# Gate and up tiles over four PSUM banks, silu in place in the ring, and down projection token tiles moved

## The chip, the cores and the metric

The kernel runs on one core of a Trainium2 chip. The metric is the device time of one launch in microseconds (us), which handles all eight batches. Lower is better.

## What is computed

For each of 8 batches an image of 256 tokens goes through an attention-free mixing layer (exponentials of keys, weighted by exponentials of a local bias matrix), an output projection, the residual and a layer norm; 128 text tokens are gathered from an embedding table and scaled. The 384 tokens of width 256 then pass 16-head self-attention of head size 16 with relative embeddings (window 4), and a mixture of 8 experts:

```python
h = _L0_tok_ref(x, ...)
h = concatenate([h, _L0_txt_ref(x_txt, W_E)], axis=1)
h = h + _L0_attn_ref(_layernorm(h), Wq, bq, ..., emb_rel_k, emb_rel_v)
h = h + _L0_ffn_ref(_layernorm(h), Wg, Wu, Wd, Wr, temperature)

# the experts: 8 of them, inner width 256, all of them computed for all tokens
gate = einsum('btd,edi->beti', x, Wg)
up = einsum('btd,edi->beti', x, Wu)
e_out = einsum('beti,eid->betd', silu(gate) * up, Wd)
out = einsum('bte,betd->btd', routing_weights(x), e_out)
```

## The kernel before

Each engine has its own instruction stream, and all of them walk one list of steps that `schedule` writes out by hand. The kernel runs the attention of batch b and, woven into it, the experts of batch b-1. The first batch runs without experts, batches 1 to 7 with those of the batch before (a loop of six and one more), and a tail does the experts of the last batch alone. So seven periods carry the woven form.

A period goes, in order: the residual of batch b-1 and its router, with the mixing layer of batch b (mix_in, mix_sums, mix_out, mix_norm); the second norm (norm_stats, norm_scale, turn_norm); the projections (project_qk, project_rel, project_v); a first pass of 24 items that computes score maxima (`maxima`), with `negate` twice to turn them over; a second pass of 24 items (`attend`) that computes scores, adds the band of relative logits, and takes exponentials, with `values` products behind; then the output transposes and projection (turn_outputs, turn_attn, turn_weights, rel_values).

Two kinds of expert work are put between these steps by strings. "h" is one half of a hidden tile's work (a whole gate or a whole up tile, six matmuls); "g" is half of that, and lets VectorE's product follow at once; "p" is one token tile of a down projection (two matmuls in the program, four in the trace). There are 16 hidden tiles (two for each of 8 experts), each with a gate and an up tile, and 24 token tiles of down projections (three for each expert, `down(e, i)`).

A gate tile is accumulated in PSUM bank 6 (G) and an up tile in bank 7 (U). ScalarE applies silu (L1162) from G into one SBUF tile, `silu`. VectorE multiplies it by U (L1471) into one of six ring slots `hidden_tiles` (four in `hT`, two in `scratch`). TensorE reads the slots in `down` (L1005) into banks 4 and 5 (D), or into U while the second pass runs (spare). VectorE adds the weighted results to `res` (L1483, `accumulate`). In TensorE's stream a gate tile n waits for the silu of tile n-1, an up tile n for the product of tile n-1 (L983 is the line of all these matmuls). The product of a tile is put into VectorE's stream when the next tile or token tile is begun.

Other lines that the prediction speaks of: L721 transposes; L853 and L858 the two matmuls of a maxima item, L1327 its reduction; L1095 and L1101 on ScalarE and L1321 on VectorE the spreading of the band of relative logits, which comes through a DMA; L897 the scores, L1348 VectorE's additions, L1123 ScalarE's exponentials, L914 the values; L1218 the scaling of a layer norm on VectorE, for which POOL computes the root (L1511, L1514); L1552 and L1554 the image layer norm's weight and bias on POOL; L1524 the text gather, L1533 the scaling of its rows, L1539 two memsets of the stacked queries and keys in the first batch.

## Time and profile before

| | us |
|---|---|
| median of 3 runs | 1181.3 (1176.19 to 1184.11) |
| the profiled execution | 1182.4 |
| its span | 1179.7 |
| TensorE busy in the span | 1001.1 (85%) |
| VectorE busy | 745.0 (63%) |
| ScalarE busy | 516.6 (44%) |
| POOL busy | 262.4 (22%) |
| mean granted clock of TensorE | 0.952 of 2.4 GHz |

Busy times add up the durations of an engine's instructions, those that overlap counted once. The clock is granted at one of two levels, 2.4 GHz (1.00) and 1.2 GHz. The trace's times are measured from the start of the span; a period of the woven form takes some 135 to 137 us.

### The profile page before, as it was taken

What the parts mean: (1) busy time and instruction counts of PE and PEld (TensorE: products, weight loads), DVE (VectorE), ACT (ScalarE), POOL (GpSimd) and SP (SyncE); (2) the same over time, 40 slices, a digit from 0 to 9 for tenths busy, and PEclk for the clock granted to TensorE, in tenths of its full rate; (3) what the DMA queues carried; (4) which work ended last, traced back from release to release, by engine and by line L of the source; (5) the groups of instructions that cost most, each with busy time, mean ns of one, the idle gap of its engine ahead of it and who ended that gap; (6) DMA issues with size and microseconds to landing.
All of it is one profiled execution on the core that took longest, in us unless ns stands there. A gap on an engine that the chain in (4) does not pass through costs nothing. (4 is left out here: it accounts for less than half of the span.)

```text
span 1179.7 us, 16827 instructions
## 1 busy us (share of the span) xinstructions
PE 1001.1 (85%) x5532; PEld 722.5 (61%) x5532; DVE 745.0 (63%) x1632; ACT 516.6 (44%) x836; POOL 262.4 (22%) x293
## 2 busy tenths in 40 slices
PE   4456689989898898989898898988889898988798
PEld 3221377637775577637776387746777377754687
DVE  5465366865578565883668655884658746785443
ACT  1264325662266523772256523664146622565210
POOL 1368131050211322040310402122210502113000
PEclk9778799999999999999999999999999999999799
DMA  7384205211070204202061101602042020702000
GB/s 149 96 208 143 43 5 131 58 32 29 7 161 19 41 20 108 61 19 56 5 156 31 38 23 38 131 19 41 19 109 61 21 53 5 169 2 43 14 1 14
DMA packets 100540, 70.16 MB, mean 59 GB/s; under 512 B 67659, under 2 KB 91723, under 8 KB 100331
## 3 DMA queue, kind: packets, MB, share of 16 engines
q1 hardware_dynamic: 99461, 68.43, 25.3%
q0 software_dynamic: 384, 1.05, 0.3%
q14 instruction: 39, 0.32, 0.1%
q8 instruction: 16, 0.26, 0.1%
q10 hardware_dynamic: 640, 0.10, 0.1%
HBM read 34.37 MB, written 16.31 MB: 43 GB/s over the span
## 5 line engine op out<-in xcount | busy, mean ns | idle before, releaser
L1609 POOL TENSOR_TENSOR bands<-scratch,one 64x432 f32<-64x432 f32 x128 | 119.2, 932 | 361.2 <-ACT scratch L1123 355.6
L1123 ACT ACTIVATE scratch<-S 128x768 f32<-128x768 f32 x192 | 154.8, 812 | 69.7 <-DVE S L1348 57.3
L1162 ACT ACTIVATE silu<-S 128x384 f32<-128x384 f32 x128 | 62.8, 491 | 278.9 <-PE S L983 185.7
L1327 DVE TENSOR_REDUCE maxima<-S 128x2 f32<-128x768 f32 x192 | 176.1, 951 | 10.1 <-PE S L858 7.9
L1348 DVE TENSOR_TENSOR S<-S,bands 64x144 f32<-64x144 f32 x384 | 154.7, 403 | 35.6 <-PE S L897 24.9
L1101 ACT ACTIVATE scratch<-scratch 32x240 bf16<-32x240 bf16 x224 | 145.2, 648 | 3.3
L1005 PE MATMUL S<-w_d,hT 128*128 128x256 f32 x576 | 136.4, 381 | 9.6 <-DVE res L1483 9.6
L853 PE MATMUL S<-k_st,q_st 128*128 128x384 bf16 x384 | 107.7, 336 | 29.2 <-ACT scratch L1095 11.5
L1005 PEld LDWEIGHTS S<-w_d,hT 128*128 128x128 f32 x576 | 107.2, 190 | 27.1 <-DVE res L1483 10.2
L897 PE MATMUL S<-q_st,k_st 128*128 128x384 bf16 x384 | 92.2, 335 | 21.8 <-ACT scratch L1123 20.5
L983 PE MATMUL S<-x_hi,wu_hi 128*128 128x384 f32 x256 | 77.5, 384 | 38.1 <-DVE hT L1471 33.8
L1483 DVE SCALAR_TENSOR_TENSOR res<-S,wgt,res 128x256 f32<-128x256 f32 x168 | 75.8, 480 | 49.1 <-PE S L1005 48.2
L1471 DVE TENSOR_TENSOR hT<-silu,S 128x384 f32<-128x384 f32 x96 | 52.9, 551 | 82.5 <-PE S L983 69.8
L914 PE MATMUL S<-scratch,v_one 128*17 128x384 f32 x768 | 83.9, 518 | 13.0 <-ACT scratch L1123 12.9
L897 PEld LDWEIGHTS S<-q_st,k_st 128*128 128x128 bf16 x384 | 26.9, 98 | 100.4 <-ACT scratch L1123 77.3
L858 PE MATMUL S<-scratch,ident_b 128*128 128x132 bf16 (+1 forms) x384 | 86.0, 224 | 0.0
L853 PEld LDWEIGHTS S<-k_st,q_st 128*128 128x128 bf16 x384 | 37.6, 98 | 77.9 <-issue 28.6
L983 PE MATMUL S<-x_lo,wg_hi 128*128 128x384 f32 x256 | 77.0, 361 | 0.0
L983 PE MATMUL S<-x_lo,wu_hi 128*128 128x384 f32 x256 | 75.9, 356 | 0.0
L983 PE MATMUL S<-x_hi,wg_hi 128*128 128x384 f32 x256 | 75.9, 379 | 0.0
L983 PEld LDWEIGHTS S<-x_hi,wu_hi 128*128 128x128 f32 x256 | 42.4, 194 | 50.5 <-DVE hT L1471 40.9
L1511 POOL TENSOR_TENSOR rstd<-mv,eps 128x3 f32<-128x3 f32 (+1 forms) x24 | 4.6, 193 | 290.7 <-DVE mv L1212 290.6
(185 smaller groups left out, 1659.3 us busy)
## 6 DMA issues: line engine op xcount, KB each, us to landing
bands<-d_band_s SPq DMA_DIRECT2D x16, 864.0 KB, 8.7
q_st<-scratch SPq DMA_DIRECT2D x48, 192.0 KB
k_st<-scratch SPq DMA_DIRECT2D x48, 192.0 KB, 3.1
d_band_w<-bands SPq DMA_DIRECT2D x32, 240.0 KB, 3.8
scratch<-d_band_t SPq DMA_DIRECT2D x32, 120.0 KB, 3.2
out<-scratch SPq DMA_DIRECT2D x8, 384.0 KB, 2.6
x_in<-in_x SPq DMA_DIRECT2D x8, 256.0 KB, 3.6
w_d<-in_L_ffn_Wg SPq DMA_DIRECT2D x2, 1024.0 KB, 8.9
```

Of the source, the lines that this page charges most:

```text
L853: pe.matmul(S[:, bank, PAD:PAD + T], q_st[:, h, i * P:(i + 1) * P], k_st[:, h, :], start=True, stop=False, skip_group_check=True)
L858: mm = pe.matmul(S[:, bank, at + w0:at + w1], ident_b[:], band_h[:, i, h, w0:w1], start=False, stop=True, skip_group_check=True)
L897: mm = pe.matmul(S[:, 2 * (n % 3) + l, PAD:PAD + T], k_st[:, h, i * P:(i + 1) * P], q_st[:, h, :], start=True, stop=True)
L914: mm = pe.matmul(S[32 * l:32 * l + VC, 6, 0:T], v_one[:, i, h, :], p_t[:, h % PTS, i, :], start=(i == VALUE_TILES[0]), stop=(i == VALUE_TI ...
L983: mm = pe.matmul(dst[:, 0:T], ws[:, e, k, m * P:(m + 1) * P], xs[:, k, :], start=(j == 0), stop=(j == 3 * KT - 1), skip_group_check=True)
L1005: mm = pe.matmul(down_at(i, spare), hidden_tiles[(FT * e + m) % R_TILES][:, i * P:(i + 1) * P], w_d[:, e, m, :], start=(m == 0), stop=(m = ...
L1101: turned_band = nc.scalar.activation(spread_band(c, heads), loaded_band(c, heads), ACT.Copy)
L1123: nc.scalar.activation(dst, S[:, c0:c0 + 2, PAD:PAD + T], ACT.Exp).then_inc(exp_done.sem, 1)
L1327: dve.tensor_reduce(dst, S[:, c0:c0 + 2, PAD:PAD + T], AX, ALU.max).then_inc(max_done.sem, 1)
L1348: dve.tensor_tensor(win, win, band, ALU.add).then_inc(sc_add.sem, 1)
L1483: dve.scalar_tensor_tensor((out_st if last else res)[:, i], down_at(i, spare), wgt[:, i, e:e + 1], res[:, i], ALU.mult, ALU.add).then_inc( ...
L1609: nc.gpsimd.tensor_tensor(bands[rows, :, :, 2 * pair:2 * pair + 2].rearrange("p i w h -> p h i w"), win, one[rows].unsqueeze(2).unsqueeze( ...
```

## The change

- The gate and up tiles of hidden tiles 1, 3 and 5 go to banks 4 and 5, which the down projections use only later; the others stay in banks 6 and 7. So for tiles up to 6 a gate or up tile waits for the tile two before (`before_in_bank`). Tile 1 also waits for ScalarE's read of the router's sums in bank 5. The first down projection now waits for the products of tiles 0 to 5, not 0 and 1.
- `silu` is gone: ScalarE writes its result into the ring slot, and VectorE multiplies in place. ScalarE waits for the down projection that last read the slot, VectorE no longer does; ScalarE's wait for the product of the tile before is gone.
- Behind the values' projection stands one token tile ("p") in the second group where there were three. In the maxima pass the first quarter tile comes one item earlier, five token tiles stand where three did, and up tile 11 is done inside the pass. Between the passes there are two token tiles and no up tile. In the score pass the token tiles stand at items 1, 3, 6, 11, 17, 23 and the last of them goes ahead of the values; one more stands behind turn_attn.
- In the first batch POOL does its two memsets before it waits for the gathered text rows.

```diff
-            ("project_qk", ""), ("project_rel", "h"), ("project_v", "hppphppp")]
-FILL_MAXIMA = "." + 6 * "g" + "ppp" + 14 * "g"
+            ("project_qk", ""), ("project_rel", "h"), ("project_v", "hppphp")]
+FILL_MAXIMA = 6 * "g" + "ppppp" + 10 * "g" + "hhh"
...
-FILL_NEGATE = "hppp"
-FILL_ATTEND = {2: "p", 4: "p", 6: "p", 11: "p", 17: "p", 23: "p"}
-FILL_OUT = [("turn_outputs", "hhh"), ("turn_attn", "hhhhhpp"), ("turn_weights", "ppp"), ("rel_values", "p")]
+FILL_NEGATE = "pp"
+FILL_ATTEND = {1: "p", 3: "p", 6: "p", 11: "p", 17: "p", 23: "p"}
+FILL_OUT = [("turn_outputs", "hhh"), ("turn_attn", "hhhhhppp"), ("turn_weights", "ppp"), ("rel_values", "p")]
...
+OTHER_BANKS = (1, 3, 5)
...
                 if n == ITEMS - 1:
+                    fill(FILL_ATTEND.get(n, ""))
                     steps.append(("values", AH // GRP - 1, VALUE_TILES[0], dict(at_start)))
...
-                fill(FILL_ATTEND.get(n, ""))
+                if n < ITEMS - 1:
+                    fill(FILL_ATTEND.get(n, ""))
...
+        def gate_bank(n):
+            return S[:, 4] if n in OTHER_BANKS else G
+        def up_bank(n):
+            return S[:, 5] if n in OTHER_BANKS else U
+        def before_in_bank(n):
+            return n - 1 if n <= max(OTHER_BANKS) + 1 else n
...
-                if n and half == 0:
-                    pe.wait_ge(free.sem, free.at(f, n))
+                if before_in_bank(n) > 0 and half == 0:
+                    pe.wait_ge(free.sem, free.at(f, before_in_bank(n)))
+                elif n == OTHER_BANKS[0] and half == 0:
+                    pe.wait_ge(r_act.sem, r_act.at(f, 1))
...
-                    pe.wait_ge(h_done.sem, h_done.at(f, ups if spare else FT * (e + 1)))
+                    pe.wait_ge(h_done.sem, h_done.at(f, ups if spare else max(FT * (e + 1), max(OTHER_BANKS) + 1)))
...
-                if n:
-                    act.wait_ge(h_done.sem, h_done.at(f, n))
-                nc.scalar.activation(silu[:], G[:, 0:T], ACT.Silu).then_inc(silu_done.sem, 1)
+                if n >= R_TILES:
+                    act.wait_ge(down_pe.sem, down_pe.at(f, 2 * ((n - R_TILES) // FT + 1)))
+                nc.scalar.activation(hidden_tiles[n % R_TILES], gate_bank(n)[:, 0:T], ACT.Silu
+                                     ).then_inc(silu_done.sem, 1)
...
-                if n >= R_TILES:
-                    dve.wait_ge(down_pe.sem, down_pe.at(f, 2 * ((n - R_TILES) // FT + 1)))
-                dve.tensor_tensor(hidden_tiles[n % R_TILES], silu[:], U[:, 0:T], ALU.mult).then_inc(h_done.sem, 1)
+                tile = hidden_tiles[n % R_TILES]
+                dve.tensor_tensor(tile, tile, up_bank(n)[:, 0:T], ALU.mult).then_inc(h_done.sem, 1)
...
             def mix_sums(b):
+                if not later(b):
+                    ones = float(np.frombuffer(np.uint32(0x3F803F80).tobytes(), np.float32)[0])
+                    for st, value in ((k_st, ones), (q_st, 0.0)):
+                        nc.gpsimd.memset(st[:].rearrange("p h t -> p (h t)").bitcast(F32), value
+                                         ).then_inc(pool_consts, 1)
+                    pool.wait_ge(pool_consts, 7 + len(NEVER_WRITTEN))
                 pool.wait_ge(txt_loaded.sem, txt_loaded.at(b, 1))
```

(The last block stood behind the scaling of the text rows before.)

## Rows read from the trace of the kernel before

**Rows 1.** Windows of one period: bounds, us, busy by engine, clock, DMA share, GB/s

```profile
336.60:364.50 27.90, 26.32 (x171) 18.67 (x171) 26.01 (x34) 20.96 (x34) 0.00 (x0) 1.00 0.32 65
...
368.50:398.60 30.10, 24.90 (x169) 9.26 (x167) 22.27 (x55) 20.67 (x29) 14.92 (x16) 1.00 0.08 21
...
436.10:453.40 17.30, 12.76 (x63) 11.67 (x62) 11.05 (x40) 3.13 (x7) 7.01 (x9) 0.90 0.00 0
...
sum 135.40, PE 121.33 PEld 88.54 DVE 91.31 ACT 64.68 POOL 27.96; mean PE 17.33 PEld 12.65 DVE 13.04 ACT 9.24 POOL 3.99
```

**Rows 2.** Timeline of TensorE, mix stage: start, duration, instruction, idle before and releaser

```profile
440.18 0.62 PE L983 MATMUL S<-x_hi,wu_hi 128*128 128x384 f32 x2 [1.60 <-DVE hT L1471]
...
441.34 0.52 PE L983 MATMUL S<-x_hi,wg_hi 128*128 128x384 f32 x2
...
447.88 0.62 PE L983 MATMUL S<-x_hi,wu_hi 128*128 128x384 f32 x2 [2.67 <-DVE hT L1471]
...
450.97 1.48 PE L721 MATMUL S<-ident,scratch 128*128 128x128 f32 x6
...
453.38 2.74 PE L814 MATMUL S<-scratch,w_q 128*128 128x384 f32 x8
```

**Rows 3.** Timeline of POOL and VectorE in the same stage

```profile
441.89 0.74 POOL L1554 TENSOR_TENSOR hid<-hid,ln_b 128x256 f32<-128x256 f32 x1
...
445.37 1.06 DVE L1218 TENSOR_SCALAR scratch<-hid,mv,rstd 128x256 f32<-128x256 f32 x3 [1.25 <-POOL rstd L1514]
...
447.27 0.55 DVE L1471 TENSOR_TENSOR hT<-silu,S 128x384 f32<-128x384 f32 x1 [0.19 <-DVE scratch L1445]
```

**Rows 4.** Timeline around the first maxima item, TensorE, VectorE and ScalarE

```profile
464.71 2.75 PE L1005 MATMUL S<-w_d,hT 128*128 128x256 f32 x12
...
464.98 0.56 DVE L1471 TENSOR_TENSOR scratch<-silu,S 128x384 f32<-128x384 f32 x1 [0.66 <-PE S L983]
...
470.44 1.29 ACT L1095 ACTIVATE scratch<-scratch 32x240 bf16<-32x240 bf16 x2 [1.40 <-DMA scratch<-d_band_t]
...
472.01 0.34 PE L853 MATMUL S<-k_st,q_st 128*128 128x384 bf16 x1 [0.90 <-DVE scratch L1321]
```

**Rows 5.** Groups of instructions of the page: busy, mean ns, idle before

```profile
L1327 DVE TENSOR_REDUCE maxima<-S 128x2 f32<-128x768 f32 x192 | 176.1, 951 | 10.1 <-PE S L858 7.9
...
L1483 DVE SCALAR_TENSOR_TENSOR res<-S,wgt,res 128x256 f32<-128x256 f32 x168 | 75.8, 480 | 49.1 <-PE S L1005 48.2
```

**Rows 6.** Timeline of the score stage: one batch, then the end in another

```profile
504.67 5.16 DVE L1348 TENSOR_TENSOR S<-S,bands 64x144 f32<-64x144 f32 x12
...
510.79 1.13 PE L1005 MATMUL S<-w_d,hT 128*128 128x256 f32 x4 [1.30 <-DVE res L1483]
...
530.11 0.84 PE L914 MATMUL S<-scratch,v_one 128*17 128x384 f32 x8 [1.67 <-ACT scratch L1123]
530.88 2.06 PE L1005 MATMUL S<-w_d,scratch 128*128 128x256 f32 x4
...
535.68 1.53 PE L721 MATMUL S<-ident,o_sb 128*128 128x128 f32 x12 [0.62 <-ACT o_sb L1127]
...
395.45 1.13 PE L1005 MATMUL S<-w_d,scratch 128*128 128x256 f32 x4
...
398.60 1.53 PE L721 MATMUL S<-ident,o_sb 128*128 128x128 f32 x12 [0.61 <-ACT o_sb L1127]
```

**Rows 7.** Timeline of POOL and VectorE in the first batch

```profile
27.55 0.60 POOL L1533 TENSOR_TENSOR hid<-txt_row,root_e 128x256 f32<-128x256 f32 x1 [10.85 <-DMA txt_row<-in_L_txt_W_E,txt_idx]
28.10 2.65 POOL L1539 MEMSET k_st<- 128x3072 f32 x1
...
33.42 0.19 POOL L1511 TENSOR_TENSOR rstd<-mv,eps 128x2 f32<-128x2 f32 x1
...
29.85 0.15 DVE L1212 BATCH_NORM_AGGREGATE mv<-stat 128x2 f32<-128x6 f32 x1
```

**Rows 8.** Timeline of TensorE in the tail

```profile
1125.84 0.62 PE L983 MATMUL S<-x_hi,wu_hi 128*128 128x384 f32 x2 [2.03 <-DVE hT L1471]
```

More of the change, by code:

```diff
@@ L183, in fusion_block @@
         wgt = sb("wgt", [P, TT, NE])
-        silu = sb("silu", [P, T])
         hT = sb("hT", [P, 4, T])
@@ L365, in half_tile @@
                     flush()
+                assert t < R_TILES or seen["down"] >= 2 * ((t - R_TILES) // FT + 1)
                 held = 0
@@ L371, in half_tile @@
                     seen["up"] += 1
-                    assert t < R_TILES or seen["down"] >= 2 * ((t - R_TILES) // FT + 1)
                     late.append(("hidden", t))
@@ L988, in gate @@
             def gate(f, n, half, held):
-                hidden_tile(f, n, half, G, wg_hi, wg_lo, gate_pe, silu_done)
+                hidden_tile(f, n, half, gate_bank(n), wg_hi, wg_lo, gate_pe, silu_done)
             def up(f, n, half, held):
@@ L993, in up @@
                     pe.wait_ge(acc_done.sem, acc_done.at(f, acc_of(held)))
-                hidden_tile(f, n, half, U, wu_hi, wu_lo, up_pe, h_done)
+                hidden_tile(f, n, half, up_bank(n), wu_hi, wu_lo, up_pe, h_done)
             def down(f, e, i, spare, ups):
@@ L1528, in mix_sums @@
             def mix_sums(b):
-                pool.wait_ge(txt_loaded.sem, txt_loaded.at(b, 1))
-                if later(b):
-                    pool.wait_ge(res_ready.sem, res_ready.at(b - 1, TT))
-                nc.gpsimd.tensor_tensor(hid[:, IT], txt_row[:], root_e[:].broadcast_to([P, E]), ALU.mult
-                                        ).then_inc(hid_ready.sem, 1)
                 if not later(b):
@@ L1541, in mix_sums @@
                     pool.wait_ge(pool_consts, 7 + len(NEVER_WRITTEN))
+                pool.wait_ge(txt_loaded.sem, txt_loaded.at(b, 1))
+                if later(b):
+                    pool.wait_ge(res_ready.sem, res_ready.at(b - 1, TT))
+                nc.gpsimd.tensor_tensor(hid[:, IT], txt_row[:], root_e[:].broadcast_to([P, E]), ALU.mult
+                                        ).then_inc(hid_ready.sem, 1)
             def mix_out(b):
```

## The prediction

> **What bounds the kernel now.** I read the windows view first, cut at the seams of one batch of the loop [rows 1]. One period sums to 135.40 us, and TensorE is busy 121.33 us of it, VectorE 91.31. So TensorE's own work is the floor of a period, 14.07 us of idle lie above it, and the stages differ. The mix stage with the seven gate and up halves (436.1 to 453.4) has 4.54 us idle in 17.30 and the only mean clock below 1.00: 0.90. The score stage (368.5 to 398.6) has 5.20 idle in 30.10, the maxima stage (336.6 to 364.5) 1.58 in 27.90 with VectorE busy 26.01, so there the two engines are near a tie.
>
> Next I read TensorE's timeline for who ends each idle time [rows 2]. In the mix stage an up tile waits 1.60 and later 2.67 us for VectorE's product of the tile before: U is one bank, and that product stands in VectorE's queue behind normalisation and router steps. The tiles that wait are up 1, up 2 (the 0.27 that is left of the 4.54) and up 3. From up 3 (447.88) to the projections' first matmul (453.38) are 5.50 us. A tile behind an idle time takes 1.16 (440.18 to 441.34), 1.05 of pace and 0.1 of refill. At full speed that stretch is three tiles of 1.05 (up 3, gate 4, up 4, with 0.1 of refill) and 0.7 us of transposes, 3.95; so 1.55 us is the half clock, 1.2 GHz in place of 2.4. The transposes (450.97) took 1.48 us as a row of 6. This fall comes in all seven batches that carry this stage, and never after the 1.60 us.
>
> **The change, step by step.** I build one period from 438.42, where gate 1's last issue slot ends; its modelled end is at 438.58, 1.60 ahead of 440.18, and a matmul's end lies some 0.16 past its slot.
>
> *Four banks, silu in the ring.* Tiles 1, 3, 5 go to banks 4 and 5. Up 1, gate 2, up 2, gate 3 run back to back; up 3 (bank 5) needs only the product of tile 1, which ends at 442.78 as before, so it waits about 0.2. Gate 4 then ends at 445.05. Next in TensorE's queue are the transposes of the normalised rows, and they come from a chain that no bank shortens: POOL's last layer norm step ends at 442.63, VectorE's statistics and POOL's root follow, and the scaling ends at 446.43 [rows 3]. TensorE waits 1.45 us there, transposes to 447.07, and up 4 waits for tile 2's product, 447.27 plus 0.55, so until 447.88: 0.8 us more. Up 4 ends at 449.05 with the refill against 453.38: 4.33 us earlier, if the clock holds. What is late next is thus the normalisation chain, and after it VectorE's queue (rank sums, then two products in a row). ScalarE no longer waits for the product before a silu; its new wait, for a ring slot, is always already met, since TensorE issued those down projections before that gate tile.
>
> Does the clock hold? Idle of 1.45 and 0.8 with 0.6 us of transposes between lies between 1.60 (no fall) and 2.67 (always). I take a fall in half of the batches at 1.55 us: +0.8 per period; the bounds are 0 and 1.55. The Trainium skill (TensorE: Matmul & The Clock Gate, section on psum-queue depth-cycling) tells of a kernel that cycles through PSUM banks, idles briefly between groups and so keeps losing its clock. By that rule the fall stays in every batch, the change's 4.33 us shrink to 2.8; I make it a rival below.
>
> *The new wait of the down projection.* Down (0,0) now waits for six products, not two, as bank 4 holds tile 5's gate. Tile 5's product runs from 464.98 to 465.54 in the trace, and TensorE began that down projection at 464.71 [rows 4]. So 0.9 us of idle, with the whole of TensorE's queue behind it.
>
> *Two token tiles fewer behind the values' projection* (the change's title says three; the string loses two). They took 1.7 us ahead of the first maxima item, which now waits for the band: ScalarE's spread starts when its DMA lands (470.44) and lasts 1.29, and TensorE started at 472.01. The DMA chain hangs on the projections and moves with them by 4.33. The first maxima item comes 4.4 us earlier, TensorE's idle before it is 0.9 less 0.9 plus 1.7 plus 0.1, so 1.8 us in place of 0.90. So the two token tiles are moved, but their place is taken by waiting. A clock fall after 1.8 us is possible; I add 0.3.
>
> *Maxima stage.* It takes in two token tiles and the up tile 11. TensorE: 26.32 plus 1.05 plus 2 x 0.9, so 29.2 us. VectorE: one product (0.55) and two accumulations (0.48 each) more, the reduction being 0.95 each [rows 5]: 26.01 plus 1.5, plus its first wait of 0.7: 28.2, and less slack. The stage grows from 27.9 to about 29.4: +1.5.
>
> *Between the passes and the score stage.* Before the first score item TensorE had up 11 and three token tiles, 4.0 us (364.5 to 368.5, between two windows); without up 11 and one token tile it is 2.15. But VectorE still has two accumulations ahead of its first addition, so its first addition comes 1.4 us earlier, not 1.8. In the stage VectorE is the one that is late at the start: 12 additions back to back from 504.67, and the down projection at 510.79 waits 1.30 for an accumulation behind them [rows 6]. With token tiles at items 1, 3, 6 that long wait becomes two shorter ones (0.75 and 0.9), and by item 12 only 0.3 us is won. In the second half VectorE has no accumulation of expert 5 left, which wins some 0.5. At the end the token tile goes ahead of the last values and fills 0.87 of the 1.67 us that TensorE waits at 530.11. Together 1.5: with the entry -2.9.
>
> The clock fell there too: the same four matmuls of the down projection take 2.06 us in one batch and 1.13 in another, and from the down projection's start to the output transposes are 4.80 against 3.15 us, 1.65 more. Five of seven batches are of the slow kind. With 0.7 us of idle in place of 1.67 I expect hardly any: 5/7 x 1.65 = -1.2, less 0.15 for what remains.
>
> *After the scores.* One token tile more in this stage (+0.87), and up 12 waits for two accumulations, not one (+0.45): +1.3.
>
> *Sum of a period:* -4.4 + 0.8 + 0.3 + 1.5 - 2.9 - 1.05 + 1.3 = -4.45 us. Seven batches have it: -31.2.
>
> *Once each.* In the first batch POOL idles 10.85 us for the gathered text rows, then does two memsets of 2.65 while VectorE's statistics (done at 30.0) wait for its root, which starts at 33.42 [rows 7]. With the memsets inside the idle time the root starts at 30.1: -3.3, and everything up to the first weights hangs on that chain; bounds 0 and -3.4. In the last batch's tail, up 2's wait of 2.03 goes [rows 8] and the 0.9 at down (0,0) comes: -1.1.
>
> The sum is 35.6 us. The profiled execution took 1182.4 us (span 1179.7), so 1146.8; that execution lies 1.1 above the median of 1181.3, so I forecast 1146.
>
> **Rivals.**
> *The clock holds everywhere* (no fall in the mix, before the maxima or in the scores): -4.45 less 1.25, so -5.7 a period: 1181.3 - 39.9 - 4.4 = 1137. For it: 1.60 us never brought a fall. Against: the two idle times are near each other.
> *The banks keep the clock low* (the cited mechanism): falls in the mix in all seven (+0.75 on my sum), at the first maxima item in all at 1.0 (+0.7), in the scores in half (+0.65): -4.45 + 2.1 = -2.35 a period, 1181.3 - 16.5 - 4.4 = 1160. The mean clock of 436.1 to 453.4 now (0.90) speaks for it.
> *The banks change nothing, the wait only moves*: the normalisation chain, VectorE's queue and the band's DMA set the first maxima item at its old time, since the DMA chain does not follow. Then -4.4 becomes 0 and a period stays at about 0 gain: 1181.3 - 4.4 = 1177. Against: the DMA is issued from ScalarE's and VectorE's outputs of the projections.
> *Slower*: VectorE falls behind in the maxima stage. Five token tiles in a row bring six accumulations into 24 reductions; if each TensorE wait on the two score banks is exposed and the clock then falls through the stage, its TensorE work of 29.2 us stretches toward twice. It decides once 4.5 us of that work runs at half clock, which eats the 4.45; at 8 us the total is 1181.3 + 7 x 3.55 - 4.4, so 1202. Against: this stage's mean clock is 1.00 now, with 1.58 us idle.
>
> **How the numbers follow.** Chances: forecast (1140 to 1153) 0.46; clock holds (below 1140) 0.19; banks keep the clock low (1153 to 1167) 0.22; wait only moves (1167 to 1181) 0.09; slower 0.04. The range of 8 in 10 is 1132 to 1163: it takes in the first three cases with the bounds of the clock (0 to 1.55), of the band wait and of the memsets. About 1% is what a measurement of this kernel can tell from no change, the runs before lying 1176 to 1184. Faster by over 1% (below 1169.5): 0.90; within 1%: 0.07; slower: 0.03.
>
> **What would show it.** TensorE's waits of L983 for L1471 fall to under a third; new idle at the transposes behind the scaling L1218 (about 1.45 a batch), at L1005 behind L1471 (0.9) and before the first maxima item (1.8); the clock of the windows like 436.1 to 453.4 above 0.93; the maxima stage near 29.4, the score stage near 29.0; the first root of POOL near 30.1. It is wrong if the first maxima item does not come 3 us or more earlier in its period, or if the clock of the maxima stage drops.

## The result, and the profile after

| | before | after |
|---|---|---|
| median | 1178.7 us (1173.8 to 1184.1, 4 runs) | 1132.1 us (1129.1 to 1135.0, 4 runs) |
| the profiled execution | 1182.4, span 1179.7 | 1129.1, span 1127.3 |
| mean granted clock | 0.952 | 0.970 |
| TensorE busy | 1001.1 (85%) | 982.6 (87%) |
| VectorE busy | 745.0 (63%) | 744.7 (66%) |

The ratio is 0.960, with an interval of 0.955 to 0.966. The forecast was 1146, its range 1132 to 1163: the change gains more than was forecast, and the median lies at the range's lower edge; the profiled execution, 1129.1, lies below it.

The windows view of one batch of the changed kernel, from the transposes of x2 to those of the next batch. The cuts between are the norm's transposes, the first maxima item, the turning of the maxima, the first score item and the output transposes. So the maxima stage (third line) and the score stage (fifth) are cut as in [rows 1], and the mix stage is cut otherwise:

```profile
409.80:430.90 21.10, 19.81 (x111) 18.40 (x111) 14.87 (x40) 5.81 (x12) 6.05 (x10) 1.00 0.02 7
430.90:451.70 20.80, 18.30 (x86) 14.54 (x86) 12.53 (x31) 8.04 (x17) 5.01 (x5) 1.00 0.61 151
451.70:480.80 29.10, 28.87 (x186) 21.30 (x187) 26.84 (x36) 21.09 (x34) 0.00 (x0) 1.00 0.31 63
480.80:482.80 2.00, 2.00 (x11) 1.70 (x12) 1.10 (x2) 1.39 (x2) 0.00 (x0) 1.00 0.00 0
482.80:511.50 28.70, 24.81 (x169) 9.34 (x167) 22.04 (x54) 20.94 (x30) 14.95 (x16) 1.00 0.08 19
511.50:539.50 28.00, 25.83 (x130) 21.90 (x130) 13.91 (x38) 6.99 (x13) 1.97 (x4) 1.00 0.28 59
sum 129.70, PE 119.63 PEld 87.18 DVE 91.29 ACT 64.27 POOL 27.98; mean PE 19.94 PEld 14.53 DVE 15.22 ACT 10.71 POOL 4.66
```

A batch sums to 129.70 us where the one of [rows 1], from one first maxima item to the next, took 135.40, and the clock column says 1.00 in each stage. From the transposes of x2 in batch 1 to those in the tail are 956.5 us before and 908.5 after, so 48.0 of the span's 52.4 us come from the seven woven batches, 6.86 each; 2.7 come from what lies before them and 1.7 from the tail.

TensorE's timeline from the mix stage to the first maxima item (in the changed kernel L1486 is the old L1471, L998 L983, L1020 L1005, L866 L853, L734 L721, L1234 L1218, L1110 L1095, L1498 L1483):

```profile
430.94 0.87 PE L734 MATMUL S<-ident,scratch 128*128 128x128 f32 x6 [1.26 <-DVE scratch L1234]
432.34 0.62 PE L998 MATMUL S<-x_hi,wu_hi 128*128 128x384 f32 x2 [0.53 <-DVE hT L1486]
...
433.50 0.81 PE L827 MATMUL S<-scratch,w_q 128*128 128x384 f32 x2
...
445.70 2.86 PE L1020 MATMUL S<-w_d,hT 128*128 128x256 f32 x12 [0.72 <-DVE scratch L1486]
...
451.73 0.34 PE L866 MATMUL S<-k_st,q_st 128*128 128x384 bf16 x1 [1.25 <-ACT scratch L1110]
```

The waits of 1.60 and 2.67 us of [rows 2] are gone. TensorE now waits for the scaling (1.26) and for one product (0.53), as the working said it would, for the product of tile 5 at down (0,0) (0.72) and for the band (1.25). The six transposes take 0.87 us, not the 1.48 of [rows 2]: the clock stays up. Summed over the execution, this line's wait for hT fell from 33.8 us to 3.7.

The maxima and score stages, which answer to [rows 6]:

```profile
480.79 0.49 PE L734 MATMUL S<-ident,maxima 128*8 128x128 f32 x3
...
482.84 0.81 PE L910 MATMUL S<-q_st,k_st 128*128 128x384 bf16 x4
...
487.07 1.13 PE L1020 MATMUL S<-w_d,hT 128*128 128x256 f32 x4 [0.89 <-DVE res L1498]
...
508.68 2.24 PE L927 MATMUL S<-scratch,v_one 128*17 128x384 f32 x24 [0.70 <-ACT scratch L1138]
511.53 1.53 PE L734 MATMUL S<-ident,o_sb 128*128 128x128 f32 x12 [0.61 <-ACT o_sb L1142]
...
515.10 0.62 PE L998 MATMUL S<-x_hi,wu_hi 128*128 128x384 f32 x2 [0.99 <-DVE res L1498]
```

The maxima stage is 29.06 us long, the score stage 28.69. The wait ahead of the last values is 0.70 where it was 1.67.

POOL in the first batch, against [rows 7]: the gathered rows come 1.3 us later in this execution and still the root starts 3.2 us earlier.

```profile
28.89 0.61 POOL L1556 TENSOR_TENSOR hid<-txt_row,root_e 128x256 f32<-128x256 f32 x1 [6.27 <-DMA txt_row<-in_L_txt_W_E,txt_idx]
30.23 0.19 POOL L1526 TENSOR_TENSOR rstd<-mv,eps 128x2 f32<-128x2 f32 x1 [0.73 <-DVE mv L1228]
```

And the tail, against [rows 8]: up 2's wait has shrunk from 2.03, and down (0,0) has one of its own.

```profile
1074.58 0.62 PE L998 MATMUL S<-x_hi,wu_hi 128*128 128x384 f32 x2 [0.21 <-DVE hT L1486]
...
1080.84 0.48 PE L1020 MATMUL S<-w_d,hT 128*128 128x256 f32 x1 [0.72 <-DVE scratch L1486]
```

### The profile page after: what moved, and what is told of

Its sections match the earlier page's. It is cut to its first block, busy times and chain, and to the rows that moved or that the text cites. A ratio compares the mean times of both kernels' runs of the same rounds, so it can differ in the third digit from the quotient of the medians.

```text
span 1127.3 us, 16799 instructions
## 1 busy us (share of the span) xinstructions
PE 982.6 (87%) x5532; PEld 709.1 (63%) x5532; DVE 744.7 (66%) x1632; ACT 515.5 (46%) x836; POOL 262.8 (23%) x293
## 3 DMA queue, kind: packets, MB, share of 16 engines
q0 software_dynamic: 384, 1.05, 0.3%
## 4 chain that ended last, share of the span: by engine, by line
PE 39%; issue 24%; DVE 15%; DMA 6%; POOL 5%; ACT 5%; SPq 4%; POOLq 0%; DVEq 0%; ACTq 0%
PE S L998 12%; PE S L1020 7%; DVE S L1364 6%; PE S L866 5%; PE S L827 4%; PE S L927 3%; PE S L910 3%; ACT scratch L1138 2%; SPq L646 2%; DMA scratch<-d_band_t 2%; PE S L871 2%; DMA txt_row<-in_L_txt_W_E,txt_idx 2%; DVE res L1498 1%; POOL rstd L1529 1%; DVE hT L1486 1%
## 5 line engine op out<-in xcount | busy, mean ns | idle before, releaser
L1020 PE MATMUL S<-w_d,hT 128*128 128x256 f32 x576 | 142.2, 384 | 14.8 <-DVE res L1498 9.1
L1177 ACT ACTIVATE hT<-S 128x384 f32<-128x384 f32 x96 | 47.1, 491 | 186.7 <-PE S L998 186.1
L866 PE MATMUL S<-k_st,q_st 128*128 128x384 bf16 x384 | 108.2, 335 | 24.2 <-ACT scratch L1110 17.5
L1020 PEld LDWEIGHTS S<-w_d,hT 128*128 128x128 f32 x576 | 104.7, 190 | 37.9 <-DVE res L1498 11.9
L1498 DVE SCALAR_TENSOR_TENSOR res<-S,wgt,res 128x256 f32<-128x256 f32 x168 | 75.7, 479 | 39.6 <-PE S L1020 38.9
L1486 DVE TENSOR_TENSOR hT<-hT,S 128x384 f32<-128x384 f32 x96 | 52.1, 550 | 66.8 <-PE S L998 64.1
L927 PE MATMUL S<-scratch,v_one 128*17 128x384 f32 x768 | 80.8, 503 | 6.3 <-ACT scratch L1138 6.2
L998 PE MATMUL S<-x_hi,wu_hi 128*128 128x384 f32 x256 | 75.2, 375 | 10.9 <-DVE res L1498 7.0
L866 PEld LDWEIGHTS S<-k_st,q_st 128*128 128x128 bf16 x384 | 37.6, 98 | 69.3 <-issue 27.3
L998 PE MATMUL S<-x_hi,wg_hi 128*128 128x384 f32 x256 | 73.6, 369 | 0.0
L998 PE MATMUL S<-x_lo,wg_hi 128*128 128x384 f32 x256 | 73.2, 349 | 0.0
L998 PE MATMUL S<-x_lo,wu_hi 128*128 128x384 f32 x256 | 73.0, 349 | 0.0
L998 PE MATMUL S<-x_hi,wg_lo 128*128 128x384 f32 x256 | 66.0, 339 | 0.0
```

The source lines that it names most:

```text
L866: pe.matmul(S[:, bank, PAD:PAD + T], q_st[:, h, i * P:(i + 1) * P], k_st[:, h, :], start=True, stop=False, skip_group_check=True)
L927: mm = pe.matmul(S[32 * l:32 * l + VC, 6, 0:T], v_one[:, i, h, :], p_t[:, h % PTS, i, :], start=(i == VALUE_TILES[0]), stop=(i == VALUE_TI ...
L998: mm = pe.matmul(dst[:, 0:T], ws[:, e, k, m * P:(m + 1) * P], xs[:, k, :], start=(j == 0), stop=(j == 3 * KT - 1), skip_group_check=True)
L1020: mm = pe.matmul(down_at(i, spare), hidden_tiles[(FT * e + m) % R_TILES][:, i * P:(i + 1) * P], w_d[:, e, m, :], start=(m == 0), stop=(m = ...
L1498: dve.scalar_tensor_tensor((out_st if last else res)[:, i], down_at(i, spare), wgt[:, i, e:e + 1], res[:, i], ALU.mult, ALU.add).then_inc( ...
```

## The experiments

The runs of a group shared one chip and one set of runs of the kernel before. Times are medians of four or five executions, ratios are to the kernel before of the same group. "Fall" is a stretch of half clock that begins in an idle time of TensorE or within 1.5 us behind it; the counts are over the seven woven batches of the one profiled execution of each kernel. A fall lasts 3.4 us in these traces and costs 1.6 where TensorE works through it: in the run banks_only, from the norm's transposes to the first maxima item are 22.2 us without and 23.8 with one, and the kernel before's score stage takes 30.1 without and 31.7 with one. Two falls in tile_first and two in scalar_wait last 6.8 us; in tile_first such a batch takes 47.9 us from the transposes of x2 to the first maxima item, where it takes 46.6 to 46.8 with a fall of 3.4 and 45.1 to 45.3 with none.

In the cuts of code below, the lines around are left out, and where a changed line is long it is cut to the entries that change.

### First group: the parts (kernel before 1180.5 us)

**banks_off.** The changed kernel with G and U for all tiles again; silu in place, the moved token tiles and the memsets stay.

```diff
-            return S[:, 4] if n in OTHER_BANKS else G
+            return G
...
-            return S[:, 5] if n in OTHER_BANKS else U
+            return U
...
-            return n - 1 if n <= max(OTHER_BANKS) + 1 else n
+            return n
...
-                    pe.wait_ge(h_done.sem, h_done.at(f, ups if spare else max(FT * (e + 1), max(OTHER_BANKS) + 1)))
+                    pe.wait_ge(h_done.sem, h_done.at(f, ups if spare else FT * (e + 1)))
```

> The changed kernel with all gate tiles in bank 6 and all up tiles in bank 7 again (and the first down projection waiting for two products); silu in place, the moved token tiles and the memsets stay. Theory A (the banks take away the waits of the mix stage and with them its fall of the clock): the waits of 1.60 and 2.67 us come back, the clock falls in each of the seven batches, a period grows by about 4.5 us, the total from 1132 to about 1165 us. Theory B (most of the gain lies in the moved token tiles and the banks are worth the 2.8 us that I gave them with the clock still falling): about 1152 us.

Measured: 1171.0 us, ratio 0.993 (0.990 to 0.996). TensorE's timeline and the windows of the two stages:

```profile
443.23 0.62 PE L998 MATMUL S<-x_hi,wu_hi 128*128 128x384 f32 x2 [2.68 <-DVE hT L1486]
...
467.43 0.33 PE L866 MATMUL S<-k_st,q_st 128*128 128x384 bf16 x1 [2.69 <-ACT scratch L1110]
```
```profile
420.70:446.40 25.70, 21.14 (x112) 19.30 (x113) 17.46 (x50) 5.29 (x11) 7.89 (x11) 0.96 0.02 5
446.40:467.40 21.00, 18.34 (x87) 15.14 (x85) 9.99 (x22) 8.67 (x18) 3.13 (x4) 0.97 0.61 148
```

The old wait is back, and the tiles taken from behind the values' projection leave an idle time of 2.69 us before the first maxima item. The clock falls behind the one in six batches of seven and behind the other in all seven. The rest of the change alone is worth 9.5 us, the banks alone (next run) 25.1, and both together 46.6 (in the runs of the result): the parts need each other.

**banks_only.** The kernel before with the four banks and silu in place, and nothing else of the change.

> The kernel before with the four banks and silu in place alone: token tiles, the order at the last score item and the memsets as before. Theory A: 4.2 us a period and 1.1 in the tail less than before, about 1148 us, and no fall of the clock in the mix stage; the falls at the end of the score stage stay in most batches. Theory B: about 1160 us, the mix stage's clock still below 1.00 in most batches.

Measured: 1155.5 us, ratio 0.979 (0.976 to 0.982). Two stretches from the norm's transposes to the first maxima item, and in the batch of the second the start of the fall:

```profile
439.20:461.40 22.20, 20.03 (x94) 16.07 (x94) 13.32 (x33) 9.46 (x19) 5.00 (x5) 1.00 0.61 144
571.30:595.10 23.80, 21.68 (x94) 17.06 (x94) 13.31 (x33) 9.28 (x18) 5.00 (x5) 0.93 0.56 134
```
```profile
571.34 0.87 PE L732 MATMUL S<-ident,scratch 128*128 128x128 f32 x6 [1.27 <-DVE scratch L1232]
572.73 0.62 PE L996 MATMUL S<-x_hi,wu_hi 128*128 128x384 f32 x2 [0.52 <-DVE hT L1484]
573.19 0.68 PE L996 MATMUL S<-x_lo,wu_hi 128*128 128x384 f32 x2
573.67 0.84 PE L996 MATMUL S<-x_hi,wu_lo 128*128 128x384 f32 x2
```

The fall comes in four of seven batches behind the two idle times, near the prediction's allowance of "half of the batches". At the end of the scores the wait of 1.67 us is unchanged, but no fall follows it here, where five did before. So eight falls fewer, some 13 of the 25 us, belong to this run; five of them are at a place that the edit did not touch. What tells a batch with a fall from one without I can't read from these rows.

**tile_first.** The kernel before, with only the last token tile ahead of the last values.

> The kernel before with one edit: at the last score item the token tile goes ahead of the values. Theory A (0.87 us of work moves into the 1.67 us of idle, and the clock no longer falls at the end of the score stage): 0.87 + 1.65 x 5/7, so 2.0 us a period, 1178.7 less 14, about 1165 us, with no fall there. Theory B (the idle that is left still lets the clock fall): 0.87 us a period, about 1173 us.

Measured: 1163.8 us, ratio 0.985 (0.980 to 0.990), its executions 1156 to 1167.

```profile
522.80 1.03 PE L1007 MATMUL S<-w_d,scratch 128*128 128x256 f32 x4
524.64 2.13 PE L916 MATMUL S<-scratch,v_one 128*17 128x384 f32 x24 [0.81 <-ACT scratch L1125]
```

The score stage is 28.9 us in every batch, against 30.1 or 31.7: 1.2 us from the order alone, where the working had 0.87, and the falls there are gone. That the order ended them is not shown, as in banks_only they are gone with the 1.67 us still there. Four of the seven batches fall behind the 2.67 us of the mix stage, so not even that idle time brings a fall each time. The time is near theory A's 1165, but partly by luck: the mix stage has three falls fewer, and two of the four that are left are longer, which was in neither theory. A batch of this run without one also gives the clock-free length up to the first maxima item before the change: 45.1 us behind the transposes of x2. Before, the mean is 46.7.

**memset_back.** The changed kernel with POOL's two memsets behind the gathered rows again.

> The changed kernel with POOL's two memsets behind the gathered text rows again, as before. I expect the root of the first layer norm at 33.4 us, not 30.1, and the total 3.3 us longer, about 1135.5. Rival: the first batch is held later by the experts' weights (their loads and POOL's splitting), and the total stays at 1132; then the first maxima item is 3.3 us later but the first scores' end is not.

Measured: 1136.6 us, ratio 0.962 (0.959 to 0.965), so 4.4 over the kernel after, whose interval overlaps. The trace shows the mechanism directly:

```profile
28.83 0.60 POOL L1548 TENSOR_TENSOR hid<-txt_row,root_e 128x256 f32<-128x256 f32 x1 [11.79 <-DMA txt_row<-in_L_txt_W_E,txt_idx]
...
31.98 2.65 POOL L1554 MEMSET q_st<- 128x3072 f32 x1
34.71 0.19 POOL L1526 TENSOR_TENSOR rstd<-mv,eps 128x2 f32<-128x2 f32 x1
```

With the rows landing at the same time (28.83 and 28.89) the root starts at 34.71 and at 30.23: 4.5 us, not the 3.3 of the working. The rival, that the weights hold the first batch, does not hold: its output transposes start at 130.03, against 125.88 in the kernel after. The medians alone would not settle it, but the other traces agree. The transposes of x2 in batch 1 start at 151.6 to 155.6 us in the four kernels with the old order, and at 147.1 to 150.8 in eleven of the twelve with the new one. The twelfth, one_more, has 154.4 for another reason (third group).

### Second group: which idle time brings the clock down (kernel before 1182.0 us)

**gate_behind**, the changed kernel with

```diff
-   ("rank_sum", "hhh"), ("turn_norm", "h")
+   ("rank_sum", "hh"), ("turn_norm", "hh")
```

> The kernel after, with gate 4 put behind the transposes of the normalised rows instead of ahead of them: where TensorE idled 1.27 us, worked 0.6 and idled 0.53, it now idles once, 1.27 plus the 1.05 of the gate tile, 2.3 us, and the 0.53 behind it goes. Clock aside that is +0.5 us a batch, +3.6 in all. Theory A, that one idle time of this length at this place brings the clock down (after 2.67 us it fell in 27 of 28 batches so far): a fall of 3.4 us of half clock in all seven batches, each costing the 1.6 us that such a fall cost here in the run with the banks alone (22.2 against 23.8 from the transposes to the first maxima item), so 1129 + 3.6 + 11.2 = 1144. Theory B, that it is the two idle times on either side of the transposes that bring it down and one alone does not: no falls, 1133.

Measured: 1139.5 us, ratio 0.965 (0.960 to 0.969).

```profile
431.24 1.54 PE L734 MATMUL S<-ident,scratch 128*128 128x128 f32 x6 [2.35 <-DVE scratch L1234]
432.43 0.99 PE L998 MATMUL S<-x_hi,wg_hi 128*128 128x384 f32 x2
...
434.39 0.51 PE L998 MATMUL S<-x_hi,wu_hi 128*128 128x384 f32 x2
```

Three batches fall behind the 2.33 us and two more before the maxima, behind waits for the band of 2.24 and 1.86. That is 3.6 us of order and 5 x 1.6 of clock on 1129: 1140.7. Neither theory holds as it stood: one idle time of that length does bring the clock down, but not in each batch. Theory A leaned on a miscount: behind 2.67 us the traces have a fall in 17 of 21 batches (before 7, banks_off 6, tile_first 4 of 7), not in 27 of 28.

**product_early**, the changed kernel with one half step of the hidden tiles ahead of the scaling:

```diff
-   ("norm_stats", "h"), ("norm_scale", ""), ("rank_sum", "hhh")
+   ("norm_stats", "hh"), ("norm_scale", ""), ("rank_sum", "hh")
```

> The kernel after, with one hidden tile's half step moved from behind the scaling to ahead of it, so that VectorE makes the product of tile 2 while it waits for POOL's root. Up 4 no longer waits 0.53 us behind the transposes; the 1.27 ahead of them stays. Clock aside -0.5 us a batch, so 1129.1 (an execution with no fall) less 3.6 = 1125.5. Theory A, that the two idle times together bring the clock down in some batches: with the second one gone no batch has a fall, all executions near 1125.5 and within 2 us of each other. Theory B, that the 1.27 us alone does it or that it comes from elsewhere: two falls an execution in the middle as in the kernel after (median 1132.1), so 1128.5 and a spread of 5 us as before.

Measured: 1127.8 us, ratio 0.954 (0.950 to 0.958). The 0.53 us behind the transposes is gone, and no batch falls there. In one batch the band comes late (2.06 us of idle at the first maxima item) and the clock falls there. The place of the falls speaks for theory A; the time is nearer to theory B's figure, and so is the spread of 5.8 us. But falls do not make all of that spread: the mean clocks of the four executions are 0.968 to 0.970, a difference of one or two falls of 1.6 us. What else can shift an execution by some 5 us is seen in one_more below.

**scalar_wait**, the changed kernel with ScalarE's old wait kept:

```diff
+                if n:
+                    act.wait_ge(h_done.sem, h_done.at(f, n))
                 if n >= R_TILES:
```

> The kernel after, with ScalarE's old wait for the product of the tile before kept ahead of each silu. Theory A: the gain is the banks' alone and this wait was no part of it; then silu 3, which stands behind the product of tile 2, comes some 1 us later, but gate 5 stands behind the projections, so TensorE does not see it: 1129 to 1134, as the kernel after. Theory B: the wait ties TensorE to VectorE's queue again, through the silu: gate tiles wait 0.5 to 1 us a batch more, 1136 to 1140.

Measured: 1144.5 us, ratio 0.969 (0.965 to 0.972): 12 us slower than the kernel after, more than either theory said. First TensorE's rows, then ScalarE's:

```profile
437.99 0.62 PE L998 MATMUL S<-x_hi,wu_hi 128*128 128x384 f32 x2 [0.53 <-DVE hT L1488]
...
440.51 1.00 PE L827 MATMUL S<-scratch,w_q 128*128 128x384 f32 x1 [1.20 <-ACT scratch L1073]
```
```profile
438.03 0.49 ACT L1179 ACTIVATE hT<-S 128x384 f32<-128x384 f32 x1 [4.56 <-DVE hT L1488]
439.20 0.49 ACT L1179 ACTIVATE scratch<-S 128x384 f32<-128x384 f32 x1 [0.68 <-DVE hT L1488]
439.59 0.87 ACT L1073 ACTIVATE scratch<-S 128x384 f32<-128x384 f32 x2
```

I had looked at the gate tiles behind the silu in TensorE's queue. What suffers is what stands behind the silu in ScalarE's: the copies of the transposed rows (L1073), for which the projections wait 1.20 us. Clock aside that is 1.5 us a batch (43.4 against 41.9 from the transposes of x2 to the first maxima item, in the one batch without a fall), 10.5 of the 12. The clock falls in the other six batches of the traced execution, which at 1152.7 us is the slowest of the five. In two of the six the fall starts behind the first two idle times, before the third; of the five batches that reach the third at full clock, four fall behind it.

**next_a**, meant to be faster: up 4 ahead of the transposes, up 5 ahead of the values' projection.

```diff
-   ("norm_stats", "h"), ("norm_scale", ""), ("rank_sum", "hhh")
+   ("norm_stats", "hh"), ("norm_scale", ""), ("rank_sum", "hhh")
...
-("project_v", "hppphp")
+("project_v", "ppphpp")
-FILL_MAXIMA = 6 * "g" + "ppppp"
+FILL_MAXIMA = "." + 6 * "g" + "pppp"
```

> A version meant to be faster: product of tile 2 ahead of the scaling, up 4 in the idle time before the transposes of the normalised rows, gate 5 behind them and up 5 ahead of the values' projection; in the maxima pass the first token tile comes after the first item, which pays back the tile of work. If TensorE's idle times at the transposes (1.27 and 0.53) are really filled, a batch is 1.0 to 1.8 us shorter: 1117 to 1122. If the idle only moves to the first maxima item, which waits for the band's transfer (the transfer follows the projections, and these come earlier by what was filled): 0 to 0.5 us a batch, 1126 to 1129. If a longer idle time at the first maxima item brings the clock down: about 1135.

Measured: 1126.4 us, ratio 0.955 (0.951 to 0.959), the second case: the idle time at the transposes is filled, and the first maxima item waits 1.1 to 2.4 us for the band all the same. In the batch with 2.37 the clock falls there, in the other six not.

### Third group: the token tiles behind the values' projection (kernel before 1181.5 us)

**tiles_back**, the changed kernel with the two token tiles put back:

```diff
-("project_v", "hppphp")]
-FILL_MAXIMA = 6 * "g" + "ppppp" + 10 * "g" + "hhh"
+("project_v", "hppphppp")]
+FILL_MAXIMA = 6 * "g" + "p.p.p" + 10 * "g" + "hhh"
```

> The kernel after, with the two down projection token tiles put back behind the values' projection and two fewer in the maxima pass; all else as after. In the kernel after, TensorE idles 1.25 us before the first maxima item, which waits for the band. Theory A, the prediction's step: before that item the two tiles (0.9 us each) only take the place of the idle time, so putting them back costs 1.8 less 1.25 = 0.5 us there, and the maxima pass, where TensorE is the busier engine with them, gives back the 1.75; net -1.2 us a batch, so 1132 - 8 = 1124. Theory B: the maxima pass goes by VectorE (reductions of 0.95 us, 24 of them, and what else it does), so two tiles fewer for TensorE save only their two accumulations (0.48 each) there, and the batch is -0.5 to 0: 1129 to 1132. Theory C, that the move itself is what the change gains by: +0.5 a batch, 1136.

Measured: 1135.6 us, ratio 0.961 (0.957 to 0.966). TensorE, then VectorE:

```profile
453.93 0.34 PE L866 MATMUL S<-k_st,q_st 128*128 128x384 bf16 x1 [0.91 <-DVE scratch L1337]
```
```profile
452.20 0.88 DVE L1498 SCALAR_TENSOR_TENSOR res<-S,wgt,res 128x256 f32<-128x256 f32 x2 [2.28 <-PE S L1020]
452.99 0.88 DVE L1337 COPY scratch<-scratch 32x240 bf16<-32x240 bf16 x2
```

The 1.75 us of work takes the place of only 0.35 of idle (1.25 to 0.91), as VectorE's copy of the band stands behind its accumulation of the last token tile. The first item comes 1.4 us later. The maxima stage gives back 1.0 (28.08 for 29.06), which is the two accumulations of 0.48 and not TensorE's 1.75. So the move itself is worth 0.4 us a batch, some 3 us in all, by these traces, which is theory C. The medians are 3.4 apart, but the intervals of the two ratios overlap (0.957 to 0.966 and 0.955 to 0.966), so the times alone do not show it.

**one_more** and **two_more** put one and two token tiles back on product_early ("hppphpp" with "pp.pp", and "hppphppp" with "p.p.p").

> The kernel of the run product_early (1127.8 us) with one more token tile behind the values' projection and one fewer in the maxima pass. The idle time before the first maxima item (1.1 to 2.1 us there) is filled by 0.9. If the maxima pass is TensorE's: -0.9 a batch, 1122. If it is VectorE's: -0.5 or less, 1125 to 1128. If the token tile delays the band instead: 1130.

> The kernel of the run product_early with two more token tiles behind the values' projection and two fewer in the maxima pass. If TensorE sets the maxima pass: 1.8 us is taken from it and 0.4 is late at the first item, so -1.3 a batch, 1119. If VectorE sets it, the second tile brings nothing: as one_more or 2 us above it.

Measured: 1124.0 us (ratio 0.951, 0.947 to 0.955) and 1126.1 (0.953, 0.948 to 0.957). In neither does the clock fall in any of the seven batches. The maxima stage is 28.96 and 28.09 us long: it loses 0.1 with the first tile and 0.9 with the second, and the first maxima item pays for the second with 1.3. two_more lies 2 us above one_more, as the case "VectorE sets it" said; one_more's 1124.0 lies between its two cases.

The traced execution of one_more is its slowest, 1128.95 us where the other three took 1123.5 to 1124.3, and it has no fall in a woven batch and the highest mean clock of the four (0.971 against 0.968). It starts late: the text indices land 4.0 us later than in the kernel after, and the first root, which waits for VectorE's statistics, comes at 34.83 instead of 30.23.

```profile
19.39 0.19 POOL L1538 TENSOR_TENSOR spare<-one 128x1 f32<-128x1 f32 x1 [17.34 <-DMA txt_idx<-in_txt_t]
...
34.83 0.19 POOL L1526 TENSOR_TENSOR rstd<-mv,eps 128x2 f32<-128x2 f32 x1 [6.10 <-DVE mv L1228]
```

**next_c** is next_a with one more token tile behind the values' projection ("ppphppp", and "." + 6 * "g" + "p.pp").

> The kernel of the run next_a (1126.4 us: up 4 in the idle time before the transposes, up 5 ahead of the values' projection), with one more token tile behind the values' projection and one fewer in the maxima pass. The idle time before the first maxima item there is 1.07 to 2.37 us. If TensorE sets the maxima pass: -0.9 a batch, 1120. If VectorE does: 1124 to 1126. No other falls of the clock than in next_a.

Measured: 1121.8 us (1120.6 to 1122.1), ratio 0.949 (0.945 to 0.954). This is the fastest version, 10 us below the kernel after, whose interval begins at 0.955. The first two windows of its batch, cut at the transposes of x2, those of the norm and the first maxima item:

```profile
406.20:427.40 21.20, 20.84 (x117) 19.44 (x117) 15.39 (x42) 5.85 (x12) 6.08 (x10) 1.00 0.02 7
427.40:447.90 20.50, 18.70 (x88) 14.95 (x88) 12.81 (x32) 8.44 (x17) 5.02 (x5) 1.00 0.64 156
```

The first window now has 0.36 us of idle; from one batch's transposes of x2 to the next are 128.6 us, 1.1 less than after. No batch falls, and the executions lie within 1.5 us of each other.

### Fourth group: what the first maxima item waits for (kernel before 1178.2 us)

**gate_last** is tiles_back with gate tile 6 behind the six token tiles ("hpppppph" for "hppphppp"), **next_d** is next_c changed the same way ("pppppph" for "ppphppp").

> The kernel of the run tiles_back (1135.6 us), with the six token tiles behind the values' projection in one row and gate tile 6 behind them instead of in their middle. There and in the kernel before, TensorE idles 0.90 us ahead of the first maxima item for VectorE's copy of the band. Theory A: that idle time is VectorE's last accumulation (0.48) and the copy (0.88) queued behind the last token tile; with 1.05 us of gate tile in between, it is gone and only the band's transfer is left: -0.5 to -0.9 us a batch, 1129 to 1132. Theory B: it is the transfer of the band that is late in any case: the idle time stays, 1135 to 1137.

> The kernel of the run next_c (1121.8 us) with gate tile 6 put behind the six token tiles in the same way. There ScalarE has spread the band by 447.55 and the first maxima item starts at 447.98, so the transfer leaves 0.4 us. Theory A: -0.4 us a batch, 1119, with TensorE's wait before the first maxima item on ScalarE's spread instead of VectorE's copy. Theory B: as next_c, 1122.

Measured: 1147.9 us (ratio 0.974, 0.970 to 0.978) and 1128.9 (0.956, 0.953 to 0.959), so 12 and 7 us slower than the kernels they start from (15 and 8 by the ratios, as this group's kernel before is faster). Both theories missed. In gate_last, TensorE, then ScalarE, then VectorE:

```profile
457.54 0.34 PE L866 MATMUL S<-k_st,q_st 128*128 128x384 bf16 x1 [1.89 <-ACT scratch L1110]
```
```profile
455.69 0.49 ACT L1177 ACTIVATE hT<-S 128x384 f32<-128x384 f32 x1 [10.73 <-PE S L998]
456.21 1.28 ACT L1110 ACTIVATE scratch<-scratch 32x240 bf16<-32x240 bf16 x2
```
```profile
453.79 1.35 DVE L1498 SCALAR_TENSOR_TENSOR res<-S,wgt,res 128x256 f32<-128x256 f32 x3 [1.62 <-PE S L1020]
455.05 0.92 DVE L1337 COPY scratch<-scratch 32x240 bf16<-32x240 bf16 x2
```

VectorE's copy is free of the accumulation at last, but gate 6's silu now stands ahead of the band's spreading on ScalarE and waits for the gate tile's end. Then the spreading takes 1.28 with nothing for TensorE to do. A batch without a fall is 1.2 us longer than in tiles_back (131.36 against 130.14 from one norm's transposes to the next), so 8 or 9 of the 12 us. The rest would be falls: the traced execution has three, and it is the fastest of the four. In the orders that were tried, whatever is last behind the values' projection holds the queue of the engine that serves it.

## Why the prediction missed

**The step that failed is "Does the clock hold?"** with the three allowances that follow from it (0.8 at the transposes, 0.3 before the maxima, 0.15 in the scores, 1.25 us a batch). In the profiled execution after, none of the seven batches has a fall, so this is 8.8 of the 17.7 us between the 1146.8 of the sum and 1129.1. The allowance was not absurd. Behind the same two idle times (1.27 and 0.53) four of seven batches fall in banks_only, two each in memset_back and tiles_back, none in the kernel after and none in gate_last: eight of 35. The spread of the kernel after, 1129.1 to 1135.0 at mean clocks of 0.970 to 0.964, is what three or four falls of 1.6 us would make, so I estimate that the median holds two, 0.4 to 0.5 us a batch and not 1.25. That is worked out from the mean clocks, and not shown: only one execution was traced, and the stretch ahead of the woven batches has half clock of its own, 54.6 to 64.9 us of it in the traces.

Where the allowances came near, part of it is luck. Half of the batches at the transposes was met by banks_only (four) and by the kernel after not at all. In the scores, 1.05 us was forecast for falls that a shorter wait would end, and five did go; but in banks_only they are gone with the wait as long as before, so the reason given is not shown.

**The price of a fall was right**: 1.55 was said, 1.6 measured, and 12 falls (seven in the mix, five in the scores) made 19 us of the kernel before.

**The stages were mis-sized by 0.8 us a batch.** Clock aside, +1.5 (maxima), -2.9 (between the passes and scores) and +1.3 (after the scores) make -0.1; measured is +1.1 (maxima, 27.93 to 29.06), -1.9 (between the passes, 3.97 to 2.05), -1.4 (scores, 30.09 to 28.70) and +1.3, so -0.9. The last token tile ahead of the last values won 1.2 by itself (tile_first), and the maxima stage took in two token tiles and an up tile for 1.1 us, since TensorE's 28.87 us of work fill it to 0.2.

**The path to the first maxima item was nearly right.** From the transposes of x2 it is 41.9 us after, against 45.1 before without a fall: -3.2, where 4.4 less the 1.55 of clock is -2.85, so 0.35 us a batch too little. These three misses, 8.8, 5.6 and 2.5 us over seven batches, make 16.9 of the 17.7. The idle time at the transposes was forecast at 1.45 (1.26), behind them 0.8 (0.53 at up 4), at down (0,0) 0.9 (0.72), before the first maxima item 1.8 (1.25).

**"ScalarE no longer waits for the product before a silu" had no price of its own** in the sum, and was counted with the banks. Putting the wait back into the changed kernel costs 12 us (scalar_wait).

**"The two token tiles are moved, but their place is taken by waiting"** holds as a description and missed the gain: they freed VectorE's queue ahead of the band, so the move wins 1.4 at the first item and pays 1.0 in the maxima stage.

**Memsets and tail.** -3.3 was forecast for the start; the runs show 4.5 for the memsets with the rows landing alike, and 2.7 between the two profiled executions. The tail gave 1.7 for 1.1. Together the two are 4.4, as forecast, by two misses that cancel.

**The rivals.** "The clock holds everywhere" (1137) is what happened in the traced execution, and it too was 8 us high, by the stages and the path to the first maxima item. "The banks keep the clock low" (1160) fell: the falls went from 12 to 0, and with the banks alone from 12 to 4, those in the mix from 7 to 4. By the rule of the Trainium skill (TensorE: Matmul & The Clock Gate, section on psum-queue depth-cycling) a kernel that idles briefly between groups on cycled banks keeps losing its clock. These traces show a brief idle time (1.27 and 0.53 us) doing that in eight of 35 batches, and more banks took longer idle times away; cycling through four of them rather than two added no falls. "The wait only moves" and "slower" fell too: the first maxima item came 4.8 us earlier, and the maxima stage's clock is 1.00.

## What to carry to other kernels

When an in-order chain of engines is loosened at one place, list what stands behind each loosened instruction in its own engine's queue, not only who reads its result: here the silu's wait cost 12 us through the copies queued behind it, and a gate tile moved for VectorE's sake cost 12, falls included, through the silu ahead of the band. Parts of such a change are not to be judged one by one; without the banks the moved token tiles brought a fall before the maxima in every batch. Where the clock falls in some batches, cost it as a chance per batch and keep the clock-free length apart, since only the latter can be added up from rows.

## What the hardware showed

- In the mix stage of these 16 traces the granted clock fell behind an idle time in a share of the batches. It fell never behind a single one of 1.27 (21 batches: product_early, one_more, two_more) nor behind 1.60 (21 batches: before, banks_off, tile_first), in 3 of 7 behind 2.33 to 2.48, and in 17 of 21 behind 2.67 (7, 6 and 4 of 7). With a second idle time of 0.53 close behind the 1.27 it fell in 8 of 35, and in 2 of 7 more in scalar_wait; of the five batches there that reached a third of 1.20 at full clock, in 4. (In the last woven batch the first two are 1.42 and 0.37.)
- Before the first maxima item it fell never behind an idle time of up to 1.82 us, in 6 of 17 batches behind 1.86 to 2.06 (3 of 7 in gate_last, 1 of 7 in next_d, with 1.9 in both), and in 9 of 9 behind 2.24 to 3.29 (seven of them in banks_off).
- Length is not all: the same idle time of 1.67 at the end of the scores (1.44 in the last woven batch) was followed by a fall in five batches before and in none of banks_only. Why stays open. The batches of one execution follow each other alike and only one execution of each kernel was traced, so these shares rest on fewer cases than they count.
- Single executions of one kernel differ by 5 us, and not through falls alone: one_more's slowest has none in a woven batch, and its first root comes 4.6 us later than in the kernel after. The executions of next_c, with no idle time above 1 us ahead of its first maxima item, agree within 1.5 us.
